# A gated feed-forward stage with 8-bit activations: one of its two biases added by TensorE, rounding scaled on ScalarE, and its tiles written out in pairs across blocks

## The edit

The gate's bias goes into the PSUM sum: after the four matmuls of a half (two for the gate, two for the value), a fifth with six rows adds (1/token scale) x (bias/weight scale), each number split into three bfloat16 pieces, six products of pieces in all. ScalarE then takes Silu straight from PSUM with the token's scale. GpSimd makes the pieces of 1/scale, TensorE turns them, ScalarE evicts them. ScalarE, not VectorE, multiplies the gated values by their reciprocal scale and adds the rounding constant. The loop is replaced by blocks written out; two tiles of a block are measured and rounded close to each other, and tiles 2 and 3 of a block are rounded, turned, projected and added to x in the next block's program. The statistics, the reciprocal square root and the application of the next layernorm are spread over the block. In the diff, "..." also stands for removed functions, which are printed above.

```diff
@@ -1114,7 +1113,7 @@
         qs = sb("qs", [P, BT])
         qr = sb("qr", [P, BT])
-        def quantise(link, src, mid, dst, factor, least, qs=qs, top=None):
+        def quantise(link, src, mid, dst, factor, least, qs=qs, top=None, scales=None):
             link(nc.vector.tensor_reduce(out=amax[:, :], in_=src, axis=AX, op=ALU.max, apply_absolute_value=True))
@@ -1123,6 +1122,9 @@
             else:
                 link(nc.vector.tensor_scalar(qs[:, :], amax[:, :], factor, least, ALU.mult, ALU.max))
             link(nc.vector.reciprocal(qr[:, :], qs[:, :]))
+            if scales is not None:
+                for k in range(2):
+                    nc.vector.tensor_scalar(scales[:, k, :], qs[:, :], gam[:, k:k + 1], None, ALU.mult)
             for t in range(BT):
                 ins = nc.vector.tensor_scalar(mid[:, t, :], src[:, t, :], qr[:, t:t + 1], ROUND, ALU.mult, ALU.add)
...
@@ -1563,21 +1564,24 @@
         ATTN2_LINKS = 17
+        SPLITS2 = ((0, 0), (0, 1), (0, 2), (1, 0), (1, 1), (2, 0))
         gwT, at = part(late, 0, [P, 2, KC, FF2], BF16)
         owT, at = part(late, at, [P, MC, DIM], BF16)
-        gb_b, at = part(late, at, [P, 2, FF2])
+        b_rows, at = part(late, at, [len(SPLITS2), FF2], BF16)
+        b_flat, at = part(late, at, [P, FF2 // P])
+        b_parts, at = part(late, at, [P, 3, FF2 // P], BF16)
+        vb_b, at = part(late, at, [P, FF2])
         ob_b, at = part(late, at, [P, DIM])
         gam, at = part(late, at, [P, 3])
         gamr, at = part(late, at, [P, 3])
         assert at <= 5632, at
         gam_part = sb("gam_part", [P, 3])
         to_whole = sb("to_whole", [P, 2])
-        tok_scale = sb("tok_scale", [P, 2, BT])
+        tok_scale = sb("tok_scale", [P, 2, 2, BT])
         bit_raw_in = sem("bit_raw_in")
...
+            sp.dma_start(b_flat, a["gb2"].rearrange("(p n) -> p n", p=P)).then_inc(bit_b_in, 16)
+            for dst, n, w in ((vb_b, "vb2", FF2), (ob_b, "ob2", DIM)):
                 sp.dma_start(dst, a[n].rearrange("(o n) -> o n", o=1).broadcast_to([P, w])).then_inc(bit_b_in, 16)
+        def bit_rows(sp):
+            sp.wait_ge(b_split, 1)
+            for j, (_, piece) in enumerate(SPLITS2):
+                sp.dma_start(b_rows[j:j + 1, :], b_parts[:, piece, :]).then_inc(bit_b_in, 16)
         def bit_sums(k):
             if k == 0:
                 nc.vector.wait_ge(bit_raw_in, 48)
             nc.vector.tensor_reduce(out=gam_part[:, k:k + 1], in_=raw[:, k * 2048:(k + 1) * 2048], axis=AX,
-                                    op=ALU.add, apply_absolute_value=True).then_inc(gam_part_ready, 1)
+                                    op=ALU.add, apply_absolute_value=True).then_inc(gam_step, 1)
         def bit_prep_vector(dve, link):
-            dve.wait_ge(gam_done, 1)
...
             link(nc.vector.tensor_scalar(gam, bank[0][:, 0:3], 1.0 / (FF2 * DIM), 1e-5, ALU.mult, ALU.max))
-            nc.vector.reciprocal(gamr, gam).then_inc(gam_ready, 1)
+            nc.vector.reciprocal(gamr, gam).then_inc(gam_step, 1)
+            dve.wait_ge(gam_step, 5)
+            dve.wait_ge(bit_b_in, 48)
+            link(nc.vector.tensor_scalar(b_flat, b_flat, gamr[:, 0:1], None, ALU.mult))
+            for piece in range(3):
+                ins = nc.vector.tensor_copy(b_parts[:, piece, :], b_flat)
+                if piece < 2:
+                    link(ins)
+                    link(nc.vector.tensor_tensor(b_flat, b_flat, b_parts[:, piece, :], ALU.subtract))
+                else:
+                    ins.then_inc(b_split, 1)
         def bit_prep_tensor(pe):
-            pe.wait_ge(gam_part_ready, 3)
-            nc.tensor.matmul(bank[0][:, 0:3], ones[:, :], gam_part[:, :], start=True, stop=True).then_inc(gam_done, 1)
-            pe.wait_ge(gam_ready, 1)
...
@@ -1620,17 +1642,22 @@
         b_intT, at = part(work, at, [P, KC, BTOK], BF16)
         bg, at = part(work, at, [P, 2, 512])
         bv, at = part(work, at, [P, 2, 512])
+        r_rest, at = part(work, at, [P, BT])
+        r_parts, at = part(work, at, [P, BT, len(SPLITS2)], BF16)
+        r_rows, at = part(work, at, [len(SPLITS2), BTOK], BF16)
         bh, at = part(work, at, [P, 2, FF2])
         bh_int, at = part(work, at, [P, 2, FF2], BF16)
         bh_intT, at = part(work, at, [P, 2, MC, P], BF16)
-        hmax, at = part(work, at, [P, 2])
-        hrec, at = part(work, at, [P, 2])
+        hmax, at = part(work, at, [P, BT])
+        hrec, at = part(work, at, [P, BT])
         assert at <= 13 * 1024, at
         b_int_ready = sem("b_int_ready")
         b_turned = sem("b_turned")
         b_intT_ready = sem("b_intT_ready")
         b_gv = sem("b_gv")
-        bg_ready = sem("bg_ready")
+        r_parts_ready = sem("r_parts_ready")
+        hrec_ready = sem("hrec_ready")
+        h_rounded = sem("h_rounded")
         b_silu = sem("b_silu")
         bv_ready = sem("bv_ready")
         bh_ready = sem("bh_ready")
@@ -1645,120 +1672,195 @@
         def bit_tensor(pe, ph):
             pe.wait_ge(bit_w_ready, 3)
-            def gate_value(b, t, f, before=None):
+            def gate_value(b, t, f):
                 n = 2 * t + f
-                if n >= 3:
-                    pe.wait_ge(bv_ready, 8 * b + n - 2)
-                elif before is not None:
-                    pe.wait_ge(bv_ready, 8 * before + (7, 8, 6)[n])
+                for done in (b_silu, bv_ready):
+                    if n >= 3:
+                        pe.wait_ge(done, 8 * b + n - 2)
+                    elif b > 0:
+                        pe.wait_ge(done, 8 * (b - 1) + (7, 8, 6)[n])
                 for k in range(2):
                     for c in range(KC):
...
+                        nc.tensor.matmul(bank[2 * (n % 3) + k], b_intT[:, c, t * P:(t + 1) * P],
+                                         gwT[:, k, c, f * 512:(f + 1) * 512], start=c == 0, stop=k == 1 and c == KC - 1)
+                if n == 0:
+                    pe.wait_ge(b_intT_ready, 2 * b + 2)
+                nc.tensor.matmul(bank[2 * (n % 3)], r_rows[:, t * P:(t + 1) * P],
+                                 b_rows[:, f * 512:(f + 1) * 512], start=False, stop=True).then_inc(b_gv, 1)
+            def turn_ints(b):
                 pe.wait_ge(b_int_ready, b + 1)
+                if b > 0:
+                    pe.wait_ge(bh_intT_ready, BT * (b - 1) + 2)
                 for c in range(KC):
                     for t in range(BT):
                         ins = nc.tensor.transpose(bf_bank(6)[:, c * BTOK + t * P:c * BTOK + (t + 1) * P],
                                                   b_int[:, t, c * P:(c + 1) * P], ident_h[:, :])
                 ins.then_inc(b_turned, 1)
-            def out_proj(b, t):
+            def turn_parts(b):
+                pe.wait_ge(r_parts_ready, b + 1)
+                pe.wait_ge(b_intT_ready, 2 * b + 1)
+                for t in range(BT):
+                    ins = nc.tensor.transpose(bf_bank(6)[0:len(SPLITS2), t * P:(t + 1) * P], r_parts[:, t, :], ident_h[:, :])
+                ins.then_inc(b_turned, 1)
+            def turn_gated(b, t):
                 pe.wait_ge(bh_int_ready, BT * b + t + 1)
-                if t > 0:
+                if b > 0 or t > 0:
                     pe.wait_ge(bh_intT_ready, BT * b + t)
+                if t == 2 and b + 1 < BLOCKS:
+                    pe.wait_ge(b_intT_ready, 2 * (b + 1) + 2)
                 for m in range(MC):
                     ins = nc.tensor.transpose(bf_bank(6)[:, m * P:(m + 1) * P], bh_int[:, t % 2, m * P:(m + 1) * P],
                                               ident_h[:, :])
                 ins.then_inc(bh_turned, 1)
+            def project(b, t):
                 pe.wait_ge(bh_intT_ready, BT * b + t + 1)
-                if t >= 1:
+                if t == 0:
+                    pe.wait_ge(x_done, updated(ph, b))
+                else:
                     pe.wait_ge(out_read, (BT - 1) * b + t)
-                else:
-                    pe.wait_ge(x_done, updated(ph, b))
                 for m in range(MC):
                     ins = nc.tensor.matmul(bank[7][:, (t % 2) * DIM:(t % 2 + 1) * DIM], bh_intT[:, t % 2, m, :],
                                            owT[:, m, :], start=m == 0, stop=m == MC - 1)
                 ins.then_inc(b_out, 1)
-            def block_(b, last):
-
+            pe.wait_ge(x_done, updated(ph, 0))
+            turn_ints(0)
+            pe.wait_ge(bit_b_in, 48 + 16 * len(SPLITS2))
+            turn_parts(0)
+            for b in range(BLOCKS):
+                gate_value(b, 0, 0)
+                gate_value(b, 0, 1)
                 gate_value(b, 1, 0)
                 gate_value(b, 1, 1)
...
+                if b > 0:
+                    turn_gated(b - 1, 2)
+                gate_value(b, 2, 0)
+                if b > 0:
+                    turn_gated(b - 1, 3)
+                    project(b - 1, 2)
+                gate_value(b, 2, 1)
+                if b > 0:
+                    project(b - 1, 3)
+                turn_gated(b, 0)
```

(235 more changed lines are left out.)

46 lines of the change are left out of this document (7 added, 39 removed).

## The program it belongs to

```python
def bit_linear(x, w, b):
    gamma_x = clip(max(abs(x), -1, keepdims), 1e-05)
    x_dq = clip(round(x * 127 / gamma_x), -128, 127) * gamma_x / 127
    gamma_w = clip(mean(abs(w)), 1e-05)
    w_dq = clip(round(w / gamma_w), -1, 1) * gamma_w
    return einsum('bsd,hd->bsh', x_dq, w_dq) + b

gate = silu(bit_linear(x, gate_w, gate_b))      # 256 -> 1024
val  = bit_linear(x, val_w, val_b)              # 256 -> 1024
return bit_linear(gate * val, out_w, out_b)     # 1024 -> 256
```

## Baseline

| | |
|---|---|
| median of 3 runs | 1603.65 us (1602.88 to 1605.0) |
| profiled execution, its own time | 1606.97 us |
| span of its trace | 1605.2 us |
| busy in the span: PE, DVE, ACT, POOL | 1268.8, 1004.4, 475.0, 322.4 us |
| mean granted TensorE clock | 0.902 of full speed |
| bit stage, from the first VectorE instruction of it to the last add to x | 923.4 to 1082.5 us |

### Profiler output for the unedited kernel

How to read it: one execution, slowest core, us unless ns; L and a number is a source line. 1 busy time by engine, 2 the same in 40 slices (tenths; PEclk the granted TensorE clock), 3 DMA queues, 4 the chain that set the end, 5 groups by cost and what they waited for, 6 DMA issues and landing times.

```text
span 1605.2 us, 19990 instructions
## 1 busy us (share of the span) xinstructions
PE 1268.8 (79%) x6670; PEld 714.3 (45%) x6670; DVE 1004.4 (63%) x2401; ACT 475.0 (30%) x664; POOL 322.4 (20%) x318
## 2 busy tenths in 40 slices
PE   0127999999979999967777645555898989999997
PEld 0114454545434455645544523222454545456554
DVE  8994453535254346648787799984888888822222
ACT  3462121222103133322332222220454545531110
POOL 2120000000022500014552233334343334000000
PEclk9987999999979999978998766675999999999999
DMA  9100000002000010011011000003232222100001
GB/s 321 32 13 1 0 0 0 0 0 108 1 20 0 0 67 0 0 27 27 2 24 27 0 22 0 0 1 89 87 92 77 88 76 89 41 1 0 0 0 52
DMA packets 67984, 55.75 MB, mean 35 GB/s; under 512 B 24405, under 2 KB 61141, under 8 KB 67669
## 3 DMA queue, kind: packets, MB, share of 16 engines
q1 hardware_dynamic: 67284, 54.73, 11.3%
q10 hardware_dynamic: 640, 0.26, 0.1%
HBM read 39.97 MB, written 14.68 MB: 34 GB/s over the span
## 4 chain that ended last, share of the span: by engine, by line
PE 64%; DVE 19%; issue 11%; ACT 2%; POOL 2%; DMA 1%; DVEq 1%; SPq 0%; POOLq 0%; ACTq 0%
PE banks L1021 7%; PE banks L2034 7%; PE banks L420 6%; PE banks L637 6%; PE banks L416 5%; PE banks L854 3%; PE banks L1028 3%; PE banks L846 3%; PE banks L427 3%; PE banks L431 3%; PE banks L1999 2%; DVE sb_work L1778 2%; PE banks L1346 1%; DVE sb_work L2271 1%; PE banks L1984 1%
## 5 line engine op out<-in xcount | busy, mean ns | idle before, releaser
L2271 DVE TENSOR_REDUCE sb_work<-banks 128x2 f32<-128x512 f32 x256 | 164.7, 685 | 46.1 <-PE banks L1999 43.9
L2143 ACT ACTIVATE sb_work<-banks 128x1024 f32<-128x1024 f32 x128 | 130.9, 1024 | 125.2 <-PE banks L2020 125.1
L537 DVE TENSOR_TENSOR sb_work<-sb_work,banks 128x512 f32<-128x512 f32 x72 | 49.4, 685 | 127.8 <-ACT sb_work L504 127.8
L1459 POOL TENSOR_TENSOR sb_work<-sb_work,sb_consts 128x512 f32<-128x512 f32 x64 | 68.5, 1103 | 248.4 <-ACT sb_work L1403 232.1
L1021 PE MATMUL banks<-sb_work,sb_shelf 128*128 128x512 f32 x256 | 114.9, 594 | 0.0
L420 PE MATMUL banks<-sb_work,sb_shelf 128*128 128x512 f32 (+1 forms) x192 | 93.9, 640 | 8.6 <-DVE sb_work L580 8.6
L504 ACT ACTIVATE sb_work<-banks 128x512 f32<-128x512 f32 x72 | 42.9, 596 | 183.3 <-PE banks L416 116.2
L637 PE MATMUL banks<-sb_work,sb_ctx_nat 128*64 128x512 f32 (+15 forms) x512 | 90.8, 514 | 7.8 <-DVE sb_work L699 7.8
L997 POOL TENSOR_TENSOR sb_late<-sb_w2n 128x1024 f32<-128x1024 f32 x10 | 22.7, 2267 | 366.6 <-DVE sb_work L691 366.0
L1100 DVE TENSOR_TENSOR sb_work<-sb_work,banks 128x512 f32<-128x512 f32 x32 | 22.0, 687 | 113.6 <-ACT sb_work L1086 113.6
L416 PE MATMUL banks<-sb_work,sb_shelf 128*128 128x512 f32 (+1 forms) x192 | 84.9, 593 | 0.0
(11 more groups left out here) (284 smaller groups left out, 2478.3 us busy)
## 6 DMA issues: line engine op xcount, KB each, us to landing
sb_work<-scratch SPq DMA_DIRECT2D x64, 192.0 KB
scratch<-sb_work SPq DMA_DIRECT2D x32, 192.0 KB, 2.1
sb_work<-ctx_t SPq DMA_DIRECT2D x16, 256.0 KB, 4.2
scratch<-sb_work SPq DMA_DIRECT2D x32, 128.0 KB, 2.1
sb_work<-ctx_t SPq DMA_DIRECT2D x4, 512.0 KB, 3.6
sb_ctx_nat<-ctx SPq DMA_DIRECT2D x1, 2048.0 KB, 11.0
sb_raw<-wguT SPq DMA_DIRECT2D x1, 2048.0 KB, 15.3
scratch<-sb_work SPq DMA_DIRECT2D x32, 64.0 KB, 1.8
```

Of the source, the lines that this page charges most:

```text
L1459: ins = nc.gpsimd.tensor_tensor(km_[:, hf, k, :, :], keys.unsqueeze(1).broadcast_to([P, 8, SEQ]), hm2.unsqueeze(2).broadcast_to([P, 8, SEQ ...
L2143: nc.scalar.activation(pt3[:, h % 2, :, :], o, ACT.Exp).then_inc(exp3, 1)
L2271: nc.vector.tensor_reduce(out=mx3[:, tc, k, 2 * hp:2 * hp + 2], in_=bank[u % 2].rearrange("p (h s) -> p h s", h=2), axis=AX, op=ALU.max).t ...
```

## Timing with the edit

The edit saved 1.2% of the run time.

The changed kernel takes 1583.81 us (median of 4 runs, 1582.68 to 1585.52), the one before 1603.36 us beside it: 0.9877 of it, 95% interval 0.986 to 0.9894, so 1.2% faster. The profiled execution of it took 1582.68 us, with a span of 1580.9 us.

The account below looks back on a forecast made before the run. VectorE was taken to bound the bit stage; 9.6 us of a block moved off, less 2.5 us of waits, saves about 28 us over four blocks, less 1 to 3 us: 1603.65 - 26, about 1578 us (1568 to 1590).

Parts of the forecast that it names:

- way to the other side: Bit stage: four engines hand round one buffer pair; two 5 us waits per block, about 37 us, 1608 us; slower given 0.04.
- A block of about 30 us: Bit stage: a block, 37.0 us before, takes about 30 us after VectorE's relief and new waits.
- 9.6 us of work from VectorE: Per block: eight evictions (5.4 us) and four scalings (about 4.2 us) leave VectorE, all on the path.
- 2.5 us back to new waits: Per block: products waiting for two buffers, scaling crossing to ScalarE and back, and less TensorE slack cost 2.5 us.
- about 27 us: Bit stage: VectorE's own work falls to about 27 us of a block.
- about 28 us: Bit stage: four blocks together save about 28 us.
- Start and end were to give back 1 to 3 us: Turning pieces for the first block, and the last two tiles with no next block to hide in, cost 1 to 3 us.
- The scaling of 1.80 us: VectorE, per block: one scaling takes 1.80 us beside GpSimd's long add, the others 0.75 us or a little more.
- the 16 us forecast: Per block: scalings cost ScalarE 1.02 us each, like an eviction of 1024 elements, so it stays under 16 us.
- TensorE at about 24 us of a block at the clock of before: Eight six-row matmuls and four small turns add about 3 us, bringing TensorE to about 24 us of a block.

## Review

### Why the prediction was right

The forecast was 1578 us (1568 to 1590), 26 us less, against 1583.8 us measured, 19.6 us less. Its mechanism, VectorE's work off the path of a stage that VectorE bounds, is what the runs show, with one condition that the forecast left out. That the terms of its sum came out so near is in part luck.

- The main cause. With the gate's eviction and the scaling both back on VectorE, the new order left as it is, the bit stage takes 158.3 us, as long as the 159.2 us before; with both moved it takes 133.4 us. Put back alone, the scaling costs 7.1 us and the gate's eviction 15.4 us of the stage. The two moves are what the gain is made of.
- The condition. The same moved operations in the old order of tiles give a stage of 161.7 us and a kernel of 1612.4 us, no faster than before. VectorE's work falls there by 38.9 us, but it then stands 25.7 us before its casts for ScalarE and 26.5 us for TensorE (8.8 us before the change). The gain needs both halves of the change: the moves take the work away, the order gives VectorE something else to do while ScalarE scales. The forecast named this loss as its way to the other side, two waits of 5 us in each block and 1608 us. In the old order VectorE's idle time grows by just that, from 15.2 to 56.6 us of the stage, 10.4 us a block. What the forecast did not see is that the reordering was what kept it away. Which part of the order does it (tiles measured in pairs, two tiles carried over, the layernorm spread), and how much of the wait for TensorE comes from its lower granted clock there (0.63 against 0.81), was not separated.
- A block of about 30 us: measured 29.87 us, by two errors that cancel. The forecast took 9.6 us of work from VectorE and gave 2.5 us back to new waits. In a block of the changed kernel VectorE's busy time is 7.6 us less (27.47 against 35.10 us) and its idle time only 0.5 us more. The moved work itself was sized rightly: in the old order VectorE's busy time falls by 38.9 us, 9.7 us a block. But in the new order the same VectorE instructions take 111.9 us of the stage instead of 105.1 us, 1.7 us more a block. What grew are small ones on 128x4 elements, most of them the layernorm's, each beside an instruction of GpSimd (shown further down). The forecast's "about 27 us" for VectorE is luck too: it is 37.0 - 9.6 us, as if VectorE had been busy for the whole block, where 35.10 - 9.6 us is 25.5 us.
- Four blocks give 4 x (37.0 - 29.87) = 28.5 us, forecast about 28 us. Start and end were to give back 1 to 3 us: the stage less four blocks was 159.2 - 4 x 37.0 = 11.2 us and is 133.4 - 4 x 29.87 = 13.9 us, so 2.7 us. The stage as a whole: 25.8 us, forecast 26 us.
- Two readings on the side. The scaling of 1.80 us ran beside GpSimd's products (977.27 to 979.76 us), not beside its long add, which had ended at 977.3 us; the sum used only the 1.80 us. On ScalarE a scaling took 1.24 us and not 1.02 us, and ScalarE still came to 15.03 us of a block, under the 16 us forecast.
- TensorE at about 24 us of a block at the clock of before: right for that clock, since the same matmuls in the old order took 24.64 us of a block at 0.68. In the changed kernel they took 20.18 us, for the granted clock of a block was 0.90 there. The sum did not hang on it.
- The step that failed is the unspoken one, that what follows the stage keeps its time. It took 6.3 us more. Of these, 4.4 us are a gap of 3.0 us where VectorE jumps back in the loop of the next stage, and TensorE's lower clock behind it. Sixteen memsets of 128x1 ahead of that loop removed the gap, took the step that holds it from 22.3 to 18.0 us and what follows the stage from 528.9 to 524.6 us. Nothing else differs between the two kernels, and with the gate's eviction, the scaling or both put back the gap is not there either. So it hangs on how many instructions VectorE has ahead of the loop and not on what the bit stage computes. That the gap is a wait for a fetch of instructions is inferred. The Trainium skill, "Runtime: NRT & Kernel Launch", section "Instruction fetch mechanics", says that a taken branch whose target lies outside the fetched window waits for a fetch. The traces agree: with the gap the profile's queue of instruction fetches moves 34 packets, 10 of them from the jump back on, and in the kernel before, without it, 27 and 4. About 1 us more is the next stage's first four matmuls, 2.06 us where they took 1.12 us (granted clock 0.50 in the 20 us from there on, 0.61 before); the remaining microsecond was not traced.

### What to carry to other kernels

Taking work from the busiest engine pays only if that engine has other work in its program order while the helper runs: look at what stands between the producer and the consumer of each hand-over, and reorder in the same change. Judge such a change by the length of its own stage in the trace, since another length of the code ahead can cost some microseconds in a loop that comes later (3.0 and 4.9 us here). A loop behind code whose length has changed is worth a look at its jump back. And where a forecast of a block comes out, compare busy and idle time with it one by one: here each was off by 2 us, and the two errors cancelled.

### What the hardware showed

- A jump back in VectorE's code waited 3.04 and 2.99 us in two traces of one program, 0.28 us with sixteen instructions more ahead of the loop, and 4.87 us with the moved operations in the old order of tiles.
- A VectorE instruction on 4 elements can wait for a GpSimd instruction. In the changed kernel, start us, us:

```profile
990.80 1.26 POOL L1841 TENSOR_TENSOR sb_work<-sb_work 128x512 f32<-128x512 f32 x1 [2.25 <-ACT sb_work L1783]
```

```profile
990.64 0.16 DVE L133 TENSOR_TENSOR sb_nt<-sb_nt,sb_ve 128x4 f32<-128x4 f32 x1
990.84 1.25 DVE L134 SCALAR_TENSOR_TENSOR sb_rs<-sb_nt,sb_rs 128x4 f32<-128x4 f32 x1
992.12 0.16 DVE L132 SCALAR_TENSOR_TENSOR sb_nt<-sb_rs 128x4 f32<-128x4 f32 x1
```

L134 has two inputs in SBUF and ends when the product does. It is one of three waits of this sort in a block of 29.9 us, 1.09, 0.53 and 0.97 us above the usual times of their instructions, 2.6 us in all. The Trainium skill, "SBUF — State Buffer", section "Who interferes with whom", has the rule: a VectorE instruction with two SBUF inputs contends with a GpSimd instruction that reads SBUF. The trace agrees for the first two; the third, a tensor_scalar (128x4, 1.14 us beside a product), has one tensor as input, and that sentence does not cover it. The order decides how often it happens. L134's group in the changed kernel and the same instructions in the old order of tiles:

```profile
L134 DVE SCALAR_TENSOR_TENSOR sb_rs<-sb_nt,sb_rs 128x4 f32<-128x4 f32 x12 | 5.2, 435 | 0.4
```

```profile
L134 DVE SCALAR_TENSOR_TENSOR sb_rs<-sb_nt,sb_rs 128x4 f32<-128x4 f32 x12 | 2.0, 163 | 0.4
```

- A matmul of six rows (419 ns on the mean) costs almost what one of 128 rows costs in the same stretch (444 ns), both with 512 columns.
- Scaling 1024 float32 elements of SBUF on ScalarE took 1238 ns on the mean, where VectorE's instruction for it took 750 ns alone.
